# Two graph and two feed-forward layers on one core: second-layer sums, feed-forward sums and z turns put elsewhere, last store in two parts

## The diff under test

Seven things are done. The expert number of the first tile is read on TensorE after its slots are turned, and that of the second after the first layer; the idle matmuls before them go from 6 to 17 and no longer stand behind the read. The experts' sums are added to the bias in two instructions, one for each PSUM bank, with a count each, and TensorE waits for the bank that it writes. In the last stage the second aggregation goes to the other banks; two turns of z are put inside an aggregation and inside a feed-forward product; VectorE adds one half of a feed-forward sum between the request for the inverse root and z and the other half behind z; and the feed-forward product waits for each third of the hidden layer by itself. The last tile is stored in two halves of the columns, with the last 13 rows from ScalarE's queue. The product of the attention vectors moves two steps down.

```diff
@@ -666,12 +666,17 @@
                         sp.dma_start(XR[lo:hi, t, :], x2_t[lo:hi, t, :]).then_inc(s_rows[t], 16)
                     if t == 3:
                         sp.dma_start(WP.rearrange("p m d -> p (m d)"), ffn_rows[:, 1, :]).then_inc(s_wf, 16)
-                for t in range(NT):
+                for t in range(NT - 1):
                     sp.wait_ge(s_yd7, 2 * t + 2)
                     for lo, hi in SHARES:
                         sp.dma_start(out_t[lo:hi, t, :], Y7[lo:hi, t % 2, :]).then_inc(s_st7[t % 2], 16)
-                for j in range(2):
-                    sp.wait_ge(s_st7[j], 32 * NB)
+                for g in range(2):
+                    half = slice(g * HALF, (g + 1) * HALF)
+                    sp.wait_ge(s_yd7, 2 * NT - 1 + g)
+                    lo, hi = SHARES[0]
+                    sp.dma_start(out_t[lo:hi, NT - 1, half], Y7[lo:hi, 1, half]).then_inc(s_st7[1], 16)
+                sp.wait_ge(s_st7[0], 32 * NB)
+                sp.wait_ge(s_st7[1], 32 * NB + 32)
 
             @block.gpsimd
             def _(pool):
@@ -733,7 +738,7 @@
                 answer_inverse_sqrt(pool, gdeg[:, :])
 
                 def scatter(j):
-                    pool.wait_ge(s_yc, j + 1)
+                    pool.wait_ge(s_yc, 2 * j + 2)
                     nc.gpsimd.indirect_dma_start(
                         out=y_rows, out_offset=bass.IndirectOffsetOnAxis(ap=slot_out[:, j:j + 1], axis=0),
                         in_=YS[:, j % 2, :], in_offset=None).then_inc(s_ys[j % 2], 16)
@@ -864,7 +869,7 @@
                     k, at = slot_of(n)
                     if n == 5:
                         turn_projections()
-                    if n == 9:
+                    if n == 11:
                         project_attention()
                     if at == 0 and node_tile(k - 2) is not None:
                         project(k - 2, 1)
@@ -1078,11 +1083,11 @@
 
                     def second_layer(j, between=None):
 
-                        if j:
-                            pe.wait_ge(s_yc, j)
                         for g in range(2):
                             if g and between:
                                 between()
+                            if j:
+                                pe.wait_ge(s_yc, 2 * j - 1 + g)
                             for m in range(MH):
                                 if not g:
                                     pe.wait_ge(s_hg, MH * j + m + 1)
@@ -1091,11 +1096,12 @@
                                                        start=(m == 0), stop=(m == MH - 1))
                             ins.then_inc(s_y, 1)
 
+                    keep_busy(exact, O[:, 1, 2, :], 17)
+                    turn_slots(0)
                     pe.wait_ge(s_eid, 1)
-                    experts = [expert_of(pe, j) for j in range(2)]
-                    keep_busy(exact, O[:, 1, 2, :], 6)
-                    turn_slots(0)
+                    experts = [expert_of(pe, 0)]
                     first_layer(0)
+                    experts.append(expert_of(pe, 1))
                     turn_slots(1)
                     for j in range(NS):
                         if j < NS - 1:
@@ -1151,7 +1157,7 @@
 
                     pe.wait_ge(s_fcs, KF)
                     pe.wait_ge(s_pjs, KF)
-                    pe.wait_ge(s_yc, NS)
+                    pe.wait_ge(s_yc, 2 * NS)
                     nc.tensor.transpose(pa[0:NT, 0, 0:P], dinv[:, :], ident[0:P, 0:P]).then_inc(s_drt, 1)
                     keep_busy(exact, pw[:, 1, 1, :], 26)
                     turn_z(0)
@@ -1196,18 +1202,20 @@
                                 pe.wait_ge(s_ul, NT + t - 1)
                             weigh(t, hidden(t), GW2)
 
-                    def aggregate(t, exact):
-
-                        if t:
+                    def aggregate(t, exact, between=None):
+
+                        if t >= 2:
                             pe.wait_ge(s_od, t)
                         for s in range(NT):
+                            if between and s == NT - 2:
+                                between()
                             if t == 0:
                                 pe.wait_ge(s_ul, 2 * NT - 1 if s < NT - 1 else 2 * NT)
                             c = (CSR if exact else CS)[:, s, t * P:(t + 1) * P]
                             for part, u in enumerate((UH, UL)):
                                 for g in range(2):
                                     x = u[:, s, g * HALF:(g + 1) * HALF]
-                                    ins = nc.tensor.matmul(pw[0:P, 0, g, 0:HALF], c, x if exact else x.bitcast(F32),
+                                    ins = nc.tensor.matmul(pw[0:P, t == 1, g, 0:HALF], c, x if exact else x.bitcast(F32),
                                                            start=(s == 0 and part == 0), stop=(s == NT - 1 and part == 1))
                         ins.then_inc(s_o, 1)
 
@@ -1223,16 +1231,19 @@
                                                        ZT7[:, b % 2, k, :], start=(k == 0), stop=(k == KF - 1))
                             ins.then_inc(s_h7, 1)
 
-                    def ffn_out(t):
+                    def ffn_out(t, between=None):
                         b, j = divmod(t, 2)
-                        if j == 0:
-                            pe.wait_ge(s_g7, MH * b + MH)
                         if t == 0:
                             pe.wait_ge(s_ul, 2 * NT)
+                            pe.wait_ge(s_od, 2)
                         for g in range(2):
+                            if g and between:
+                                between()
                             if t:
                                 pe.wait_ge(s_yd7, 2 * t - 1 + g)
                             for m in range(MH):
+                                if j == 0 and g == 0:
+                                    pe.wait_ge(s_g7, MH * b + m + 1)
                                 ins = nc.tensor.matmul(pw[0:P, 1, g, 0:HALF], HT[:, m, j * P:(j + 1) * P],
                                                        WP[:, m, g * HALF:(g + 1) * HALF], start=(m == 0),
                                                        stop=(m == MH - 1))
@@ -1244,18 +1255,21 @@
                         aggregate(0, exact)
                         aggregate(1, exact)
                         turn_z(NT)
-                        aggregate(2, exact)
-                        turn_z(NT + 1)
+                        aggregate(2, exact, lambda: turn_z(NT + 1))
                         for b in range(NB):
                             if 0 < b < NB - 1:
                                 aggregate(2 * b + 2, exact)
                             ffn_hidden(b)
                             if b < NB - 1:
                                 aggregate(2 * b + 3, exact)
-                            for j in range(2):
-                                ffn_out(2 * b + j)
-                                if b < NB - 1:
-                                    turn_z(NT + 2 * b + 2 + j)
+                            ffn_out(2 * b)
+                            if b < NB - 1:
+                                turn_z(NT + 2 * b + 2)
+                            if b < NB - 2:
+                                ffn_out(2 * b + 1)
+                                turn_z(NT + 2 * b + 3)
+                            else:
+                                ffn_out(2 * b + 1, (lambda: turn_z(2 * NT - 1)) if b < NB - 1 else None)
 
                     after_weights(exact)
 
@@ -1560,6 +1574,11 @@
                         act.wait_ge(s_h7, MH * b + m + 1)
                         nc.scalar.activation(HT[:, m, :], pa[:, (MH * b + m) % 2, 0:BN], ACT.Gelu_apprx_tanh,
                                              bias=bf[:, m:m + 1]).then_inc(s_g7, 1)
+                lo, hi = SHARES[1]
+                for g in range(2):
+                    half = slice(g * HALF, (g + 1) * HALF)
+                    act.wait_ge(s_yd7, 2 * NT - 1 + g)
+                    act.dma_start(out_t[lo:hi, NT - 1, half], Y7[lo:hi, 1, half]).then_inc(s_st7[1], 16)
 
             @block.vector
             def _(dve):
@@ -1986,13 +2005,12 @@
 
                     if j >= 2:
                         dve.wait_ge(s_ys[j % 2], 16 * (j // 2))
-                    for g0, g1 in ((0, 1), (1, 2)) if j == NS - 1 else ((0, 2),):
-                        dve.wait_ge(s_y, 2 * j + g1)
-                        ins = nc.vector.tensor_tensor(
-                            YS[:, j % 2, :].rearrange("p (g d) -> p g d", g=2)[:, g0:g1, :], py[:, g0:g1, 0:HALF],
-                            be2[:, bass.ds(experts[j], 1), :].rearrange("p e (g d) -> p (e g) d", g=2)[:, g0:g1, :],
-                            ALU.add)
-                    ins.then_inc(s_yc, 1)
+                    for g in range(2):
+                        dve.wait_ge(s_y, 2 * j + g + 1)
+                        nc.vector.tensor_tensor(
+                            YS[:, j % 2, g * HALF:(g + 1) * HALF], py[:, g, 0:HALF],
```

(29 more changed lines are left out.)

## The program it belongs to

```python
x = x + graph_attention(layernorm(x), src, dst)      # 12 heads of 64, softmax over a node's edges, relu
x = x + experts(layernorm(x))                        # 4 experts, only the one with the highest gate counts:
                                                     #   gelu(z @ W1[e] + b1[e]) @ W2[e] + b2[e], 768 -> 384 -> 768
x = x + gcn(layernorm(x), src, dst)                  # A = D^-1/2 C D^-1/2, C[dst, src] counts edges
                                                     #   relu(A @ (z @ W1) + b1), then A @ (h @ W2) + b2
x = x + ffn(layernorm(x))                            # new_gelu(z @ W0' + b0') @ W1' + b1', 768 -> 384 -> 768
```

## The kernel as it stood

| | |
|---|---|
| time, median of 3 runs | 1016.12 us (1015.55 to 1020.09) |
| profiled execution: its own time, and its span | 1018.48 us, 1016.7 us |
| TensorE matmul, busy | 985.9 us (97%) |
| VectorE, ScalarE, GpSimd, busy | 596.1 us (59%), 312.1 us (31%), 67.7 us (7%) |
| granted clock of TensorE, mean | 0.995 |
| chain of work that ended last | TensorE 89%, VectorE 5%, issue 3%, ScalarE 2% |
| TensorE's wait for the copied attention vectors near the start | 0.5 us, once |

### Its profile

One profiled execution on the slowest core, in us unless ns is written; L12 is line 12 of the kernel. 1 busy time (PEld: TensorE's weight loads), 2 busy tenths in 40 slices (PEclk: granted clock), 3 DMA queues, 4 the chain that ended last, 5 costly groups with the idle time before them and its releaser, 6 DMA issues.

```text
span 1016.7 us, 15893 instructions
## 1 busy us (share of the span) xinstructions
PE 985.9 (97%) x5716; PEld 797.7 (78%) x5716; DVE 596.1 (59%) x1266; ACT 312.1 (31%) x888; POOL 67.7 (7%) x134
## 2 busy tenths in 40 slices
PE   8999999999999999998999999999999999999997
PEld 6777678999999999986566656667996557888885
DVE  8887799999999999995123237541111112333331
ACT  3444344665565566443111121221111110110100
POOL 2100000000000000133122211000000000000000
PEclk9999999999999999999899999999999999999999
DMA  6000010111111111017772539122001006010101
GB/s 161 2 1 1 1 56 13 40 38 38 42 46 46 52 37 37 14 58 252 242 248 84 187 124 305 46 82 98 1 1 46 1 1 180 19 31 31 31 8 55
DMA packets 40017, 69.99 MB, mean 69 GB/s; under 512 B 21074, under 2 KB 24926, under 8 KB 39448
## 3 DMA queue, kind: packets, MB, share of 16 engines
q1 hardware_dynamic: 37321, 58.85, 18.3%
q0 software_dynamic: 2080, 10.23, 3.1%
q10 hardware_dynamic: 559, 0.16, 0.1%
HBM read 50.10 MB, written 19.12 MB: 68 GB/s over the span
## 4 chain that ended last, share of the span: by engine, by line
PE 89%; DVE 5%; issue 3%; ACT 2%; POOL 1%; DVEq 0%; POOLq 0%; ACTq 0%
PE O L972 19%; PE pw L1148 15%; PE pc L840 8%; PE pa L1177 7%; PE O L969 6%; PE pw L1210 6%; PE ph L1065 5%; PE py L1089 5%; PE pa L1222 3%; PE pf L805 2%; PE pw L1236 2%; PE pf L840 2%; PE pct L817 1%; PE pt L1136 1%; PE pt L1052 1%
## 5 line engine op out<-in xcount | busy, mean ns | idle before, releaser
L972 PE MATMUL O<-X,masks 125*125 125x260 f32 x1200 | 276.6, 329 | 0.0
L969 PE MATMUL O<-X,CSR 125*125 125x130 f32 x1080 | 244.6, 227 | 0.0
L972 PEld LDWEIGHTS O<-X,masks 125*125 125x125 f32 x1200 | 221.3, 187 | 0.1
L1800 DVE SCALAR_TENSOR_TENSOR masks<-a2b,NA,CSR 125x375 fp32r<-125x375 f32 (+1 forms) x360 | 211.9, 647 | 6.1 <-PE O L972 4.6
L969 PEld LDWEIGHTS O<-X,CSR 125*125 125x125 f32 x1080 | 203.6, 189 | 0.0
L2066 DVE SCALAR_TENSOR_TENSOR UL<-pw,dinv,UH 125x768 fp32r<-125x768 f32 x20 | 20.3, 1017 | 107.7 <-ACT UH L1534 107.7
L1148 PE MATMUL pw<-W 128*125 128x384 f32 x240 | 79.1, 486 | 0.8 <-ACT W L1527 0.8
L840 PE MATMUL pc<-ohs_a,ohd 125*125 125x512 f16 x375 | 77.4, 345 | 0.7 <-DVE ohs_a L1610 0.7
L1148 PE MATMUL pw<-region,xr_or_h 128*125 128x384 f32 x240 | 77.6, 486 | 0.0
L1148 PEld LDWEIGHTS pw<-region,xr_or_h 128*125 128x125 f32 x240 | 45.0, 188 | 32.1
L1610 DVE TENSOR_SCALAR ohs_a<-iota,srcf 125x1250 f16<-125x1250 f16 x128 | 69.4, 542 | 0.0
(11 more groups left out here) (254 smaller groups left out, 1440.8 us busy)
## 6 DMA issues: line engine op xcount, KB each, us to landing
a2b<-a_rows SPq DMA_DIRECT2D x12, 610.4 KB
W<-in_L_ffn_W SPq DMA_DIRECT2D x4, 1152.0 KB
WM<-in_L_ffn_W SPq DMA_DIRECT2D x4, 1152.0 KB
xr_or_h<-in_x SPq DMA_DIRECT2D x10, 336.0 KB
XH<-in_x SPq DMA_DIRECT2D x12, 280.0 KB
z_rows<-region SPq DMA_DIRECT2D x10, 336.0 KB
region<-y_rows SPq DMA_DIRECT2D x10, 336.0 KB
x_rows<-xr_or_h SPq DMA_DIRECT2D x10, 336.0 KB
```

Of the source, the lines that this page charges most:

```text
L969: nc.tensor.matmul(O[0:P, bank, d - d0, 2 * DP:4 * DP], CSR[:, s, d * P:(d + 1) * P], X[:, buf, s, 4:6, :].rearrange("p k d -> p (k d)"), ...
L972: ins = nc.tensor.matmul(O[0:P, bank, d - d0, 0:4 * DP], kept, X[:, buf, s, 0:4, :].rearrange("p k d -> p (k d)"), start=s == 0, stop=s == ...
L1800: nc.vector.scalar_tensor_tensor(masks[:, s, 0:(d1 - d0) * P], a2b[:, buf, d0 * P:d1 * P], NA1[:, s, bass.ds(h, 1)], CSR[:, s, d0 * P:d1 * ...
```

## Expected

TensorE, its matmuls busy for 97% of the span, bounds the kernel. About 9.5 us of waits, 1.7 of clock and about 1 of store sum to 12 us, taken as 11.5: 1004.6 us, range 1002.0 to 1009.0.

## Measured

Run time went down by 1.1%.

The changed kernel took 1006.6 us (median of 4 runs, 1004.92 to 1007.98) against 1016.56 us for the kernel before on the same chip: the medians lie 10.0 us apart. The ratio on record, 0.9887 with a 95% interval of 0.9869 to 0.9905, stands for 9.7 to 13.3 us less. The profiled execution's span went from 1016.7 to 1004.9 us, 11.8 us less; of the kernel before it was an execution above the median (1018.48 us), of the changed kernel one at the median (1006.86 us).

What follows compares the result with a forecast made beforehand.

Steps and rivals of the forecast that it cites:

- the last stage: TensorE's waits there go: feed-forward banks 4.2 us, copies of z 1.9, second aggregation 1.2, most of 0.6 for the hidden layer.
- the experts' sums: Experts' sums, freed bank by bank, take away 1.3 us of TensorE's waits before the last tile.
- the attention vectors: Near the start, moving the product of the attention vectors later gives up to 0.5 us.
- the store: At the end, the store takes 4.5 us behind the last sum; half the bytes and two queues save about 1 us.
- the two places for the sums: Last stage: one half added in the wait for the root, the other behind z, removes four waits, 4.2 us.
- The feared counter-effect: Last stage: VectorE holds z back until the feed-forward bank is ready, TensorE's waits only move; about 1012.5 us.
- The clock's 1.7 us: First expert layer: 5.81 us against 4.13 for the next; if the clock holds, 1.7 us come back.

## Review

### Why the prediction was right, and where its terms were off

The prediction was 1004.6 us with a range of 1002.0 to 1009.0; measured were 1006.6, so it held. Its sum was 12 us, and between the two profiled executions the span fell by 11.8. That the total came out is partly luck: the last stage gave more than its term, the experts' sums a little less, and the attention vectors and the store nothing or a loss.

**The main cause is the last stage.** TensorE hardly waits there any more for VectorE and ScalarE: of 8.4 us of listed waits 0.6 us are left. From its first aggregation to TensorE's last product it took 164.1 us before and 154.2 after, 9.9 of the 11.8 us. With only that stage's order put back and all the rest of the change kept, the kernel took 1015.6 us, 0.9976 of the time before, and the same waits were back (4.2 us for the feed-forward banks, 1.9 for copied z, 1.7 for an aggregation's banks, 0.6 for the hidden layer).

**The waits were read rightly, but each was priced too low.** The prediction took the idle time off the list of waits, 7.9 us for this stage. A wait also costs the work behind it: the twelve matmuls of a feed-forward product took 4.14 us after a wait and 3.87 without, the matmuls of a hidden layer 7.87 against 7.61, those of an aggregation 7.29 against 7.03. With 0.27 us for each of the eight waits that went, 7.9 becomes about 10.

**Of the two places for the sums, the one ahead of the bias addition matters most.** The prediction spoke of both together: one half of a feed-forward sum in the wait for the inverse root, the other behind z. With both halves behind the bias addition the stage took 5.2 us longer than as changed and the four waits of 1.04 us were back; with both behind z but ahead of the bias addition it took 1.3 us longer. So standing ahead of the bias addition gives about 4.0 us and the half in the wait for the root 1.3. The other 4.6 of the 9.9 us come from TensorE's side (the banks, the turns of z, the wait for each third); how they are shared among these is only read from the waits, not shown by runs. The feared counter-effect, that VectorE in its fixed order would hold z back, did not come: no turn of z was waited for in that stage.

**The experts' sums gave 1.5 us there and about 1.0 at the end.** They were forecast at 1.3. But when the experts end earlier, their results' store (3.0 us) and the load behind it (3.5 us) set the start of the next layer in place of the 26 idle matmuls, and 0.5 us was lost again. The step missed was to ask what stands next behind a wait that goes.

**The clock's 1.7 us were there between the two profiles, but not every time.** The prediction made them hang on the clock holding. In the changed kernel's profile it did: the first expert layer took 4.13 us, before 5.81. But in two of five profiled executions with the same 17 idle matmuls the granted clock still fell to 0.50 and the layer took 5.83 us; TensorE stands still for 1.6 to 2.0 us right ahead of it, because VectorE reads four expert numbers before its first copy. With 6 idle matmuls in the same place it stood still for another 2.7 us and the layer took 6.5 us; with six more of them behind the turn of the slots the standstill was 0.3 us and the layer took 4.13 us, in one execution. That the standstill decides is likely, and one execution each does not prove it.

**The 2 us by which the median missed come mostly from the base of the subtraction.** The prediction took the terms from an execution of the kernel before that lasted 1018.48 us, with the clock down at the first expert layer, and subtracted them from a median of 1016.12 us. From 1018.48 the same 11.5 us lead to 1007.0, and the changed kernel's profiled execution took 1006.86. The kernel before does not lose as much clock in every execution: of thirteen others, three with a mean granted clock of 0.999 took 1015.1 to 1016.8 us, ten with 0.993 to 0.998 took 1016.9 to 1020.0. Where it held its clock, the 1.7 us were not there to be gained; at which place these thirteen lost theirs was not traced.

**The product of the attention vectors went the wrong way.** Up to 0.5 us of gain was forecast, from a wait of 0.5 us for the copied vectors. It lost 0.4 to 0.8 us: ScalarE stood idle for 1.28 us until that product came, and its copies of it stand ahead of its copy of the first z, so TensorE's longest wait for that copy grew from 0.2 to 1.3 us. With the product put back the wait was 0.2 us again and the first projection started at 19.2 instead of 19.6 us (18.9 before).

**The store in two halves gave nothing that shows, where 1 us was forecast.** From the last sum to the end of the span it took 4.7 us in the changed kernel and 4.0 to 4.5 us in the three kernels in which only the last stage's order was altered, against 4.55 us with the store whole, before and put back. In two other kernels that store halves the end took 3.0 and 3.1 us. What differs is one block of instructions of 0.02 MB that the DMA engines load: in those two it started between the halves, 0.6 us ahead of the last, in the others together with the last store's packets, among them or right behind, and seven or eight of these then came last, one at a time. They look like the packets of the one DMA engine that carried the block. Whether half the bytes would save time by themselves is not shown, since no kernel with the store whole had the block out of its way. Which engine's program asked for it, and what moves it in time, these traces don't show; the two kernels with the short end also ran on another chip.

### What to carry to other kernels

On an engine that is busy all the time, a wait that the profile lists is worth its idle time plus the restart of what stands behind it, here 0.27 us for each. An engine that works in order should release the buffer that the busiest engine needs before it does work that nobody waits for yet; here that alone, sums ahead of a bias addition, gave 4.0 us. When an operation is moved later, look at everything that stands behind it on the engine that consumes it, not only at the wait that it removes. And subtract the terms read in a profile from the time of the execution that was profiled, not from a median that may lack some of them.

### What the runs showed of the hardware

A single instruction load of 0.02 MB near the end goes with a late last store: the end of the span came 3.0 to 3.1 us after the last sum where it started 0.6 us ahead of the last half, and 4.0 to 4.7 us where it started with, among or right behind the store's last packets. And TensorE's clock can fall or hold at the same place in the same code: with a standstill of 1.74 us ahead of the first expert layer it held in one execution (4.13 us) and fell in another (5.83 us).
